# Out-projection weight halves split straight from the load buffer, with the norm weight applied in the split

## The edit

ScalarE no longer scales the weights in place. In the first step of a half it writes `wo_hi` from `load_raw` in four copies of 128x512, each with the norm weight as scale, two before `decay` and two behind it. VectorE makes all four pieces of `wo_lo` as `load_raw * norm - wo_hi`, behind `mix` and ahead of `yt_lo`. GpSimd makes none. The norm weights are read from `par` in all cases, so the wait for `par_done` is moved ahead of the first copy; the semaphores of the scaled buffer and of the first piece are dropped.

```diff
-            def scale_wout(value, norm, tiles=range(HT)):
-
-                act.wait_ge(load_in, value)
+            def hi_wout(g, h, tiles):
+
+                act.wait_ge(load_in, load_no(b, g, 2 * h))
                 for t in tiles:
-                    nc.scalar.activation(load_raw[:, t, :], load_raw[:, t, :], ACT.Copy,
-                                         scale=norm[:, t:t + 1]).then_inc(wout_scaled, 1)
-
-            def hi_wout(n, q):
-
-                act.wait_ge(wout_scaled, n * HT)
-                nc.scalar.activation(wo_hi[:, 2 * q:2 * q + 2, :], load_raw[:, 2 * q:2 * q + 2, :],
-                                     ACT.Copy).then_inc(wout_hi_done, 1)
+                    o = PAR_NORM + h * HT + t
+                    nc.scalar.activation(wo_hi[:, t, :], load_raw[:, t, :], ACT.Copy,
+                                         scale=par[:, o:o + 1]).then_inc(wout_hi_done, 1)
...
-                act.wait_ge(par_in, 16 * (b * (GROUPS + 1) + 2))
-                scale_wout(load_no(b, 0, 0), par_next[:, PAR_NORM:])
                 first_silu(HALF_0_TILES - 1)
...
-                            hi_wout(half_no(b, g, h), 0)
+                            if s == 0:
+                                act.wait_ge(par_done, par_no(b, g))
+                            hi_wout(g, h, range(0, 2))
                         if not is_last(last, s):
                             make_decay(g, s + 1)
                         if c == 0:
-                            hi_wout(half_no(b, g, h), 1)
+                            hi_wout(g, h, range(2, HT))
...
-                            tiles = range(i * HT // len(steps[s]), (i + 1) * HT // len(steps[s]))
-                            if s == CHUNKS - 1:
-                                scale_wout(load_no(b, g, 2), par[:, PAR_NORM + HT:], tiles)
-                            if s == STEPS - 1:
-                                act.wait_ge(par_in, g * 16 + 16 * (b * (GROUPS + 1) + 3))
-                                scale_wout(load_no(b, g + 1, 0), par_next[:, PAR_NORM:], tiles)
...
-                        if s == CHUNKS - 1 and last:
-                            scale_wout(load_no(b, g, 2), par[:, PAR_NORM + HT:])
...
-                            if c == 0:
-                                pool.wait_ge(wout_hi_done, 2 * half_no(b, g, h))
-                                nc.gpsimd.tensor_tensor(wo_lo[:, 2:4, :], load_raw[:, 2:4, :], f(wo_hi[:, 2:4, :]),
-                                                        ALU.subtract).then_inc(wout_lo_done, 1)
...
+                def lo_wout(g, h):
+
+                    for t in range(HT):
+                        o = PAR_NORM + h * HT + t
+                        dve.wait_ge(wout_hi_done, g * (2 * HT) + (HT * (b * 2 * GROUPS + h) + t + 1))
+                        last = nc.vector.scalar_tensor_tensor(out=wo_lo[:, t, :], in0=load_raw[:, t, :], scalar=par[:, o:o + 1],
+                                                              in1=f(wo_hi[:, t, :]), op0=ALU.mult, op1=ALU.subtract)
+                    last.then_inc(wout_lo_done, 1)
...
-                        if c == 0:
-                            dve.wait_ge(wout_hi_done, 2 * half_no(b, g, h) - 1)
-                            nc.vector.tensor_tensor(wo_lo[:, 0:2, :], load_raw[:, 0:2, :], f(wo_hi[:, 0:2, :]),
-                                                    ALU.subtract).then_inc(wout_lo_first, 1)
                         if not is_last(last, s):
                             make_mix(g, s + 1)
+                        if c == 0:
+                            lo_wout(g, h)
```

More of the change, by code:

```diff
@@ L201, in layer_kernel @@
         gate_hi_done, gate_lo_done = sem("gate_hi_done"), sem("gate_lo_done")
-        wout_scaled, wout_hi_done = sem("wout_scaled"), sem("wout_hi_done")
-        wout_lo_first, wout_lo_done = sem("wout_lo_first"), sem("wout_lo_done")
+        wout_hi_done = sem("wout_hi_done")
+        wout_lo_done = sem("wout_lo_done")
         rows_in = [sem("rows_in0"), sem("rows_in1")]
@@ L460, in body @@
                         if s == 1:
-                            sp.wait_ge(wout_lo_first, half_no(b, g, 0))
                             load(pick_half(w_gate, g, 1), wout_lo_done, half_no(b, g, 0))
@@ L471, in body @@
                             if not last:
-                                sp.wait_ge(wout_lo_first, half_no(b, g, 1))
-                                load(pick_half(w_gate, g + 1, 0), wout_lo_done, half_no(b, g, 1))
-                            else:
-                                sp.wait_ge(wout_lo_first, half_no(b, g, 1))
-                                load(w_base, wout_lo_done, half_no(b, g, 1))
+                                    load(pick_half(w_gate, g + 1, 0), wout_lo_done, half_no(b, g, 1))
+                            else:
+                                    load(w_base, wout_lo_done, half_no(b, g, 1))
                         if s == 7 and not last:
@@ L737, in body @@
                         if c == 0:
-                            pe.wait_ge(wout_lo_first, half_no(b, g, h))
                             pe.wait_ge(wout_lo_done, half_no(b, g, h))
@@ L1019, in body @@
                             hi_load(wg_hi, load_no(b, g, 2 * h + 1), range(1, KT))
-                        if s == 0:
-                            act.wait_ge(par_done, par_no(b, g))
                         for h_dx, t, made, which in ready_dx(g, s, last):
```

## The computation

```python
y = y * jax.nn.silu(gate)
yg = y.reshape(b, l, G, GROUP_SIZE)
var = jnp.mean(yg * yg, axis=-1, keepdims=True)
y = (yg * jax.lax.rsqrt(var + EPS)).reshape(b, l, DIN) * norm_w
return y @ out_proj_w.T
```

## Where the time went without the edit

| what | value |
|---|---|
| median of 3 executions | 1931.99 us (1931.67 to 1933.4) |
| profiled execution: time, span | 1935.81 us, 1934.0 us |
| TensorE matmul busy | 1774.6 us (92%) |
| ScalarE busy | 1512.6 us (78%) |
| VectorE busy | 1450.4 us (75%) |
| GpSimd busy | 1133.9 us (59%) |
| chain that ended last | ACT 33%, DVE 28%, issue 22%, PE 10% |

### Profiler output for the unedited kernel

One profiled execution on the slowest core, in us unless ns is written; L12 is line 12 of the kernel. 1 busy time (PEld: TensorE's weight loads), 2 busy tenths in 40 slices (PEclk: granted clock), 3 DMA queues, 4 the chain that ended last, 5 costly groups with the idle time before them and its releaser, 6 DMA issues.

```text
span 1934.0 us, 33050 instructions
## 1 busy us (share of the span) xinstructions
PE 1774.6 (92%) x10664; PEld 1362.3 (70%) x10792; DVE 1450.4 (75%) x1945; ACT 1512.6 (78%) x2278; POOL 1133.9 (59%) x840
## 2 busy tenths in 40 slices
PE   5799999999999999998677999999999999999876
PEld 3577777777777777766556777777777777777654
DVE  5668778787878777776667787877878777877765
ACT  3888888888888888887248888888888888888841
POOL 3366666566656666555334666666656676666551
PEclk9999999999999999999789999999999999999987
DMA  4112111212112211111221211222121121211110
GB/s 137 60 51 73 67 67 44 77 61 77 62 49 72 72 66 47 69 50 45 88 82 54 73 67 50 72 67 71 40 77 67 72 67 44 93 50 66 45 54 23
DMA packets 48827, 124.15 MB, mean 64 GB/s; under 512 B 15136, under 2 KB 15648, under 8 KB 40336
## 3 DMA queue, kind: packets, MB, share of 16 engines
q1 hardware_dynamic: 48784, 123.60, 18.7%
HBM read 120.39 MB, written 2.88 MB: 64 GB/s over the span
## 4 chain that ended last, share of the span: by engine, by line
ACT 33%; DVE 28%; issue 22%; PE 10%; DMA 3%; POOL 1%; DVEq 1%; ACTq 1%; SPq 1%; POOLq 0%
DVE conv L1224 14%; ACT L829 5%; ACT L934 4%; ACT mix_hi L944 4%; ACT decay L934 3%; ACT wg_hi L800 3%; DVE mix L1351 3%; DMA load_raw<-w_out 3%; ACT y_sq L1007 2%; ACT xs_hi L940 2%; PE ring L504 2%; ACT yt_hi L1002 2%; PE ring L505 2%; PE ring L506 2%; ACT conv L819 2%
## 5 line engine op out<-in xcount | busy, mean ns | idle before, releaser
L1224 DVE SCALAR_TENSOR_TENSOR conv<-ring,par,conv 128x511 f32<-128x511 f32 (+2 forms) x480 | 356.4, 746 | 55.9 <-ACT conv L819 44.3
L1129 POOL TENSOR_TENSOR y<-y_sum,gate 128x512 f32<-128x512 f32 x128 | 167.6, 1309 | 307.7 <-DVE y_sum L1381 285.5
L1069 POOL TENSOR_TENSOR tile_lo<-tile_raw,tile_hi 128x512 fp32r<-128x512 f32 x162 | 234.9, 1458 | 183.2 <-ACT tile_hi L792 183.2
L1351 DVE SCALAR_TENSOR_TENSOR mix<-decay,gram 128x1024 f32<-128x1024 f32 x128 | 236.1, 1844 | 77.5 <-ACT decay L934 77.1
L504 PE MATMUL ring<-xn_hi,tile_hi 128*128 128x512 f32 x648 | 274.3, 423 | 13.3 <-POOL tile_lo L1069 9.2
L1357 DVE TENSOR_TENSOR mix_lo<-mix,mix_hi 128x1024 bf16<-128x1024 f32 x128 | 197.0, 1539 | 84.9 <-ACT mix_hi L944 84.7
L506 PE MATMUL ring<-xn_hi,tile_lo 128*128 128x512 f32 x648 | 256.0, 395 | 0.0
L505 PE MATMUL ring<-xn_lo,tile_hi 128*128 128x512 f32 x648 | 255.0, 393 | 0.0
L504 PE MATMUL ring<-wg_hi,xn_hi 128*128 128x512 f32 x536 | 220.9, 412 | 4.7 <-POOL wg_lo L1077 3.1
L504 PE MATMUL ring<-wo_hi,yt_hi 128*128 128x512 f32 x512 | 216.3, 422 | 2.8 <-DVE yt_lo L1409 2.8
L825 ACT ACTIVATE x_cm<-conv 128x512 f32<-128x512 f32 x128 | 80.7, 631 | 175.5 <-DVE conv L1224 174.1
(11 more groups left out here) (180 smaller groups left out, 4506.0 us busy)
## 6 DMA issues: line engine op xcount, KB each, us to landing
tile_raw<-w_xbc SPq DMA_DIRECT2D x160, 256.0 KB, 2.6
load_raw<-w_gate SPq DMA_DIRECT2D x32, 1024.0 KB, 4.9
load_raw<-w_out SPq DMA_DIRECT2D x32, 1024.0 KB, 4.9
part<-x_in SPq DMA_DIRECT2D x2, 1024.0 KB, 5.7
rows_rhs<-cum_rows SPq DMA_DIRECT2D x128, 6.0 KB
rows_lhs<-cum_rows SPq DMA_DIRECT2D x128, 6.0 KB
load_raw<-w_base SPq DMA_DIRECT2D x2, 1024.0 KB, 4.9
x_cm<-x_in SPq DMA_DIRECT2D x2, 1024.0 KB, 5.2
```

Source lines behind the costliest of these rows:

```text
L1069: nc.gpsimd.tensor_tensor(tile_lo[:, slot, :], tile_raw[:, slot, :], f(tile_hi[:, slot, :]), ALU.subtract).then_inc(tile_lo_done, 1)
L1129: nc.gpsimd.tensor_tensor(y[:, :], y_sum[:, :], gate[:, s % 2, :], ALU.mult).then_inc(y_done, 1)
L1224: ins = nc.vector.scalar_tensor_tensor(out=total[:, d:SEQ], in0=ring[:, bank, 0:SEQ - d], scalar=par[:, o + 3 - d:o + 4 - d], in1=total[:, ...
L1351: nc.vector.scalar_tensor_tensor(out=mix[:, :, :], in0=decay[:, :, :], scalar=1.0, in1=gram[:, c:c + 1, :].to_broadcast([P, HALF_HEADS, P] ...
```

## Forecast, written ahead of the run

No engine was taken as full in each half's first step; TensorE waits for yt_lo. At most 22 us, taken as 16 us, against at most 5.8 us gained before the groups gave about plus 10 us: 1942 us, range 1922 to 1958.

## On the chip

The kernel now needs 6.1% more time.

The changed kernel takes 2048.78 us (2047.24 to 2051.66) against 1931.83 us in the same comparison: ratio 1.0606, 95% interval 1.0592 to 1.0619, or 117 us more. The forecast was 1942 us, at most 1958 us: the direction was right, the size off by a factor of more than ten.

What follows compares the result with a forecast made beforehand.

Steps and rivals of the forecast that it cites:

- Where the path lies: First chunk step of each half: no engine full; TensorE waits for yt_lo, made by VectorE from ScalarE's yt_hi.
- Decay, and so mix, comes 0.4 us later: Critical first step of a half: ScalarE's decay, and with it VectorE's mix, was forecast 0.4 us later.
- the term for the copies themselves: ScalarE, critical step: four scaled copies replace two of 1.05 us, about 2.9 us instead of 2.1 us; decay 0.4 us later.
- The four operations 3.0 us: VectorE between mix and yt_lo: four scalar_tensor_tensor of at least 0.74 us replace one subtraction, 3.0 us in all.
- gives some back: Steps where GpSimd's subtraction stretched mix: its removal returns time, so 16 us was taken instead of 22 us.
- Plus 0.7 us: First step of each half: yt_lo starts 0.7 us later; times 32 steps, 22 us at most.
- at most 5.8 us: Before the groups, once in each of two sequences: four copies leave ScalarE, a gain of at most 5.8 us.
- I count nothing: End of the step before each critical step: ScalarE's removed copies lie beside VectorE's taps, which SiLU awaits; no gain counted.

## Afterwards

### Why the prediction was right in direction and wrong in size

The main cause of the 117 us lies in step 0, the first chunk of a group (16 such steps in the run). TensorE stands there 5.97 us instead of 1.37 us in the group shown, 5.8 us instead of 1.3 us on average, for yt_lo, the low half of y that VectorE makes for the out product. ScalarE waits for VectorE's copy of the norm weights into par, and the low pieces of the weights on VectorE are stretched by work of GpSimd that runs beside them; then TensorE's clock falls behind the standing. With the norm weights of a group's first half read from par_next, and so without the wait for par, the kernel took 1996.20 us instead of 2048.78 us; with GpSimd's xs_lo kept behind the low pieces as well, 1931.46 us, the time of the kernel before (ratio 1.0001, 0.9991 to 1.0010). Nothing of the loss is left to explain at that precision.

That last kernel comes out level because a gain pays for its pieces. They take 2.73 us in step 0; against that, mix starts 1.06 us earlier there (counted from the yt_lo of the step before), as VectorE's old subtraction of 1.23 us no longer stands ahead of it, and takes 1.78 us instead of 3.41 us.

- **Where the path lies: right.** The prediction said that in the first step of a half TensorE waits for yt_lo, fed by ScalarE's yt_hi and by VectorE behind mix. The loss was found in that wait and in the two steps behind it.
- **"Decay, and so mix, comes 0.4 us later": the step that failed most.** It counted only the longer copies and passed over the wait for par_done that the diff moves ahead of the first copy in step 0. VectorE writes par, its copy of the group's parameters, behind state, y_sum, out_tmp, acc and xs. Decay started 6.2 us behind the start of ps_diff instead of 2.4 us, so 3.8 us later, not 0.4 us. That wait put alone into the kernel before, with no other change, made it 2007.67 us (ratio 1.0389, 1.0372 to 1.0406). With the norm read from par_next decay was 0.3 us late in step 0: the term for the copies themselves was about right there. In step 4 decay came no later at all (10.55 us behind the yt_lo of the step before, 10.53 us before the change).
- **"The four operations 3.0 us", at 0.74 us each: mis-sized.** They took 4.4 to 4.5 us in step 0, and plain subtractions in their place 4.3 us, because GpSimd worked on xs_lo and state_dec at the same time; in step 4, the first step of the second half, they took 3.68 us, one of them beside xs_lo. The prediction had the warning in its own rows, one operation of this shape at 0.74 us and at 1.49 us, and set it aside in the sum. Moving only the low halves to VectorE cost 53 us. When xs_lo waited for them, all pieces took 0.73 to 0.75 us. The Trainium skill, page "SBUF — State Buffer", section "Who interferes with whom", says that a VectorE instruction with two inputs in SBUF contends with a GpSimd instruction that reads SBUF, that the port pair they share is an exclusive lock, and that issue order decides who blocks. The trace agrees: the 48 stretched pieces of the changed kernel started while a GpSimd operation ran, and each ended 0.55 us behind the end of that operation; the others took at most 0.75 us.
- **GpSimd's subtraction, whose removal "gives some back": right, and larger than taken.** The prediction took 6 us off for it, for a mix no longer stretched. With the low halves alone moved to VectorE, mix in step 0 took 2.10 us instead of 3.41 us, 1.3 us in each of 16 steps; it was not enough against the stretched pieces.
- **The clock was left out.** Behind the standing, TensorE's granted clock in the out product of step 0 was 0.50 to 0.70 over the 16 groups of the changed kernel, the level of 1.2 GHz or a mix of that level and 2.4 GHz over the stretch, and the product took 4.6 to 6.0 us instead of 3.3 us. With 24 idle matmuls put into the standing the clock stayed at 1.00, steps 1 and 2 together took 24.05 us instead of 26.05 us, and the changed kernel fell from 2048.78 to 2014.99 us. The 34 us are the cost of the fallen clock, within the sum above and not beside it. The Trainium skill, page "TensorE: Matmul & The Clock Gate", section "What's actually happening", says that the gate goes by how busy TensorE has been; the run with the idle matmuls agrees, 1.00 against 0.68 in the same product. Either delay brings the cost about: with the wait alone, and with the low halves alone, the clock in this product was 0.50 to 0.69 in 15 of the 16 groups of either kernel, and steps 1 and 2 together grew by 1.78 and 1.57 us, against 2.18 us with both. That is why the wait alone (75 us) and the low halves alone (53 us) add up to more than both.
- **"Plus 0.7 us", in each of 32 steps: near for step 4 alone, by luck, and given back.** In step 4 par is long done, and TensorE's weight loads stood 1.46 us instead of 0.86 us. Two misses work against each other in this: decay was forecast 0.4 us late and came no later, and the pieces took 0.7 us more than the 3.0 us. And the distance to step 5 shrank by 0.66 us while that to step 4 grew by 0.90 us, so this half cost 0.24 us a group.
- **The gain before the groups, "at most 5.8 us": under 1 us.** In the kernel without the wait for par and with xs_lo behind the pieces, the first yt_lo comes at 87.17 us instead of 87.91 us, and the distance from the last yt_lo of one sequence to the first of the next did not shrink (120.96 us, 120.79 us before).
- **"I count nothing" for the copies that ScalarE lost at the ends of steps 3 and 7: held.** ScalarE is busy 53 us less, but its SiLU waits for VectorE's taps in both kernels, as the prediction said: in steps 0 and 4 it starts 0.03 to 0.08 us behind the end of the last tap, before and after the change alike.

### What to carry to other kernels

Read a moved wait in a diff as carefully as a moved operation: ask what the awaited engine does ahead of it in its own order, here five VectorE operations. When work moves from GpSimd to VectorE, price it beside what GpSimd does in that moment, and ask whether the neighbour can simply come later; here one wait on GpSimd was worth 65 us. And when a change lets TensorE stand longer, look at the granted clock of the stretch behind it before summing delays.

### What the runs showed of the hardware that was not expected

- What the clock did behind the same standing differed from group to group of one execution. Without the wait for par TensorE stood 2.8 to 3.1 us in every group; the out product behind it took 3.3 us at a granted clock of 1.00 in four groups, 4.6 to 4.8 us at 0.65 to 0.69 in five, and 6.0 us at 0.50 in seven. In the changed kernel, behind 4.6 to 6.0 us of standing, no group kept 1.00. So a shorter standing cost more in the two groups shown (6.03 us behind 3.09 us, 4.66 us behind 5.97 us), but less on average (4.95 us against 5.37 us). The distance to step 1 varies with it, 12.0 to 13.6 us in the changed kernel and 10.8 to 13.5 us without the wait; with the idle matmuls it stays between 10.8 and 11.4 us.
- Mix on VectorE fell from a mean of 1.84 us to 1.50 us in the changed kernel, but taking the subtraction from GpSimd is not the only way to that: with the wait put alone into the kernel before, and that subtraction kept, the mean is 1.48 us. In step 0 of that kernel mix starts before GpSimd's subtraction (at 310.18 us against 311.16 us in one group) and takes 1.22 us.
